# Second attention: a pair's scores as two 64-row tiles from unpadded keys, in place of two full contractions over zero-padded keys

### What is the reference?

```
x = x + layernorm(attention_1(layernorm(x)))          # 16 heads of 8
h = layernorm(layernorm(x), ln_g, ln_b)
q, k, v = (h @ Wq), (h @ Wk), (h @ Wv)                # split in H = 16 heads of DH = 64
q = l2norm(q) * q_scale
k = l2norm(k) * k_scale
logits = einsum('bhid,bhjd->bhij', q, k) * 10.0
attn = softmax(where(causal, logits, -1e9))
out = einsum('bhij,bhjd->bhid', attn, v) ... @ Wo
h = layernorm(out, ln_g, ln_b)
moe = sum over 8 experts of softmax(h @ gate_w + gate_b) * (gelu(h @ w1 + b1) @ w2 + b2)
x = x + layernorm(layernorm(moe, ln_g, ln_b))
```

### What was edited?

One tile of keys with both heads' rows takes the place of the padded one, and VectorE writes it with one 128-row operation in place of two of 64 rows. Both heads' scores are computed in one place, where head 0's were: head 0's and head 1's first block, then head 0's and head 1's second block, each contracting over the head's own 64 rows. Both wait for the maxima of the pair before. The clearing of the padded tile is left out.

```diff
-        kpair = sb("kpair", [P, 2, 2, S])
+        khat = sb("khat", [P, 2, S])
...
-            def b_scores(b, p, t, first):
-                h = 2 * p + t
-                if t == 0:
-                    pe.wait_ge(b_k, b * NP + (p + 1))
-                if h >= 2 or not first:
-                    pe.wait_ge(b_m, b * H2 + (h - 1))
-                nc.tensor.matmul(S2[t][:, 0:P], qTs[:, p % 2, 0:P], kpair[:, p % 2, t, 0:P], start=True, stop=True)
-                nc.tensor.matmul(S2[t][:, P:3 * P], qTs[:, p % 2, P:2 * P], kpair[:, p % 2, t, :],
-                                 start=True, stop=True).then_inc(b_s, 1)
+            def b_scores(b, p, first):
+                pe.wait_ge(b_k, b * NP + (p + 1))
+                if p >= 1 or not first:
+                    pe.wait_ge(b_m, b * H2 + 2 * p)
+                rows = [slice(t * D2, (t + 1) * D2) for t in range(2)]
+                for t, r in enumerate(rows):
+                    nc.tensor.matmul(S2[t][:, 0:P], qTs[r, p % 2, 0:P], khat[r, p % 2, 0:P], start=True, stop=True)
+                for t, r in enumerate(rows):
+                    nc.tensor.matmul(S2[t][:, P:3 * P], qTs[r, p % 2, P:2 * P], khat[r, p % 2, :],
+                                     start=True, stop=True).then_inc(b_s, 1)
...
-                    b_scores(b, p, 0, first)
+                    b_scores(b, p, first)
                     if turn:
                         b_turn_probs(*back(b, p, 1), 0, first and p == 1)
                     if ahead:
                         b_project_v(ab, ap, first and p < 3)
                     if ahead:
                         b_project_qk(ab, ap)
-                    b_scores(b, p, 1, first)
...
-            link0(nc.vector.memset(kpair[:, :, :, :], 0.0))
-
...
-                for t in range(2):
-                    r = slice(t * D2, (t + 1) * D2)
-                    last = nc.vector.tensor_tensor(kpair[r, p % 2, t, :], QK2[p % 2][r, S:2 * S], rr[r, p % 2, 1, :], ALU.mult)
-                last.then_inc(b_k, 1)
+                nc.vector.tensor_tensor(khat[:, p % 2, :], QK2[p % 2][:, S:2 * S], rr[:, p % 2, 1, :], ALU.mult).then_inc(b_k, 1)
```

### Where does the old version spend its time?

The page is one execution under the profiler, slowest core; times in us unless marked ns, Lnnn a source line. Parts: engine busy times, 40 slices in busy tenths (PEclk is TensorE's granted clock), DMA queues, the critical chain, the costliest instruction groups (busy, mean ns, idle before and its releaser), DMA issues.

```text
span 1589.1 us, 35004 instructions
## 1 busy us (share of the span) xinstructions
PE 1486.4 (94%) x10596; PEld 1181.2 (74%) x10596; DVE 1053.2 (66%) x4391; ACT 1071.5 (67%) x2890; POOL 303.4 (19%) x360
## 2 busy tenths in 40 slices
PE   2888898888799999999999999999899999999995
PEld 1666666666577777777777777777689998999995
DVE  2888988888677777777877777777514424442444
ACT  1888888888688777787877787778544434443442
POOL 3011001102333332222322332333300000000000
PEclk7899999999899999999999999999999999999998
DMA  4544443445200000000000000000000000000000
GB/s 90 61 52 51 45 55 50 48 54 117 74 1 1 0 0 0 0 0 0 0 0 0 0 0 0 0 0 1 1 1 7 0 7 7 7 0 7 7 7 7
DMA packets 45128, 30.08 MB, mean 19 GB/s; under 512 B 2412, under 2 KB 42662, under 8 KB 45094
## 3 DMA queue, kind: packets, MB, share of 16 engines
q1 hardware_dynamic: 45094, 29.67, 12.4%
HBM read 21.27 MB, written 8.39 MB: 19 GB/s over the span
## 4 chain that ended last, share of the span: by engine, by line
PE 35%; issue 34%; POOL 12%; DVE 7%; DMA 6%; ACT 3%; SPq 2%; POOLq 1%; DVEq 0%; ACTq 0%
PE bank L729 14%; PE bank L717 11%; POOL shared L317 11%; DMA work<-qk_parts 5%; PE bank L466 2%; ACT shared L809 2%; PE bank L481 2%; PE bank L456 2%; DVE nmax L1037 2%; SPq L241 2%; DMA qk_parts<-shared 1%; DVE bst L970 1%; DVE hTres L1010 1%; ACT hTres L788 1%; PE bank L501 1%
## 5 line engine op out<-in xcount | busy, mean ns | idle before, releaser
L949 ACT ACTIVATE work<-bank,vcols 128x512 f32<-128x512 f32 x256 | 172.4, 688 | 209.7 <-PE bank L717 207.8
L317 POOL TENSOR_TENSOR shared<-shared,rblk 128x384 f32<-128x384 f32 x256 | 211.9, 828 | 516.4 <-DVE rblk L1139 516.4
L809 ACT ACTIVATE shared<-bank,nmax 128x256 f32<-128x256 f32 x512 | 216.1, 486 | 41.4 <-DVE nmax L1037 40.5
L729 PEld LDWEIGHTS bank<-w_sb,work 128*128 128x128 f32 x2048 | 237.2, 192 | 5.1
L729 PE MATMUL bank<-w_sb,work 128*128 128x128 f32 x2048 | 237.6, 275 | 0.0
L1230 DVE SCALAR_TENSOR_TENSOR acc<-bank,gch,acc 128x128 f32<-128x128 f32 x224 | 63.1, 344 | 237.5 <-PE bank L729 237.1
L1037 DVE TENSOR_REDUCE nmax<-bank 128x2 f32<-128x512 f32 x256 | 174.7, 683 | 54.9 <-PE bank L456 54.6
L466 PE MATMUL bank<-ident,shared 128*128 128x128 f32 x1024 | 164.3, 285 | 9.8 <-ACT hTres L788 9.4
L1144 DVE COPY shared<-bank 128x384 f32<-128x384 f32 x256 | 140.3, 548 | 32.9 <-PE bank L612 32.1
L876 ACT ACTIVATE shared<-shared,nmax 128x128 f32<-128x128 f32 x256 | 102.7, 401 | 74.7 <-DVE nmax L1132 73.1
L603 PE MATMUL bank<-kpair,qTs 128*128 128x256 f32 x512 | 152.9, 380 | 0.0
(11 more groups left out here) (157 smaller groups left out, 2886.3 us busy)
## 6 DMA issues: line engine op xcount, KB each, us to landing
work<-qk_parts SPq DMA_DIRECT2D x192, 64.0 KB
qk_parts<-shared SPq DMA_DIRECT2D x16, 384.0 KB, 2.5
xres<-in_L_attn_x SPq DMA_DIRECT2D x4, 512.0 KB, 5.6
fin<-in_L_ffn_w SPq DMA_DIRECT2D x8, 256.0 KB, 2.6
out<-fin SPq DMA_DIRECT2D x8, 256.0 KB, 2.3
wq_sb<-in_L_ffn_Wq SPq DMA_DIRECT2D x1, 512.0 KB
wk_sb<-in_L_ffn_Wk SPq DMA_DIRECT2D x1, 512.0 KB
wv_sb<-in_L_ffn_Wv SPq DMA_DIRECT2D x1, 512.0 KB
```

The lines of the kernel that those rows point to most:

```text
L317: nc.gpsimd.tensor_tensor(pr, pr, rblk[:, p % 2, t, :].unsqueeze(2).broadcast_to([P, 3, P]), ALU.mult).then_inc(b_pn, 1)
L729: last = nc.tensor.matmul(EB[e % 2][:, i * P:(i + 1) * P], hid[:, e % 2, c, i * P:(i + 1) * P], w2_sb[:, e * FC + c, :], start=(c == 0), s ...
L809: last = nc.scalar.activation(prob[:, k % 4, i, :], SB[score_bank(k)][:, i * S:(i + 1) * S], ACT.Exp, bias=nmax[:, k % 4, i:i + 1], scale=1.0)
L949: nc.scalar.activation(hid[:, e % 2, c, :], HB[c][:, :], ACT.Gelu_apprx_tanh, bias=vcols[:, R_B1 + e * FC + c:R_B1 + e * FC + c + 1], scal ...
```

### What were the times without the change?

| what | value |
|---|---|
| median of 3 runs | 1587.68 us (1578.72 to 1589.3) |
| span of the profiled execution | 1589.1 us |
| busy over the span: PE, DVE, ACT, POOL | 94%, 66%, 67%, 19% |
| busy in the 100 us from 900 us on: PE, DVE, ACT, POOL | 100.00, 77.31, 80.94, 30.45 us |
| granted TensorE clock in these 100 us | 1.00 |
| L863 in the 200 us from 800 us on (once in a pair) | 36 times |
| L868 and L870 in these 200 us | 687 and 631 ns each |
| L1121 (keys, 64x256, twice in a pair) | 256 times, 417 ns each |

### Did it help?

Change in run time: +0.37%.

The kernel took 1591.41 us (median of 20 runs, 1584.89 to 1598.83) against 1584.68 us for the kernel before (20 runs, 1577.0 to 1589.3): a ratio of 1.0037, 95% interval 1.0021 to 1.0053. It became slower by 0.37%, about 6 us (3 to 8 us by the interval); the two medians lie 6.7 us apart.

What follows compares the result with a forecast made beforehand. The prediction took a closed loop through ScalarE, about 5.2 us a pair, as the second attention's limit, not TensorE. Of a possible 55 us it granted 0.05 us a pair, 6 us in all: 1582 us, range 1552 to 1604.

Steps and rivals of the forecast that it cites:

- The mechanism of the prediction: Second attention, between L593 and L622: TensorE would reach the wait for ScalarE's value copy L863 earlier and wait longer.
- the row halves overlap: Head scores in 64-row halves overlap as L622's column halves do; if not, 28 us slower, 1616 us (slower by over 1%: 0.17).
- 0.43 was put: Scores of a pair on TensorE, about 1.3 us: overlapping row halves gain 0.43 us, or 55 us over 128 pairs.
- I grant about 0.05 us a pair, 6 us in all: Second attention: gain left from pairs where TensorE came last and from the drain of the last sequence.
- The path through ScalarE was taken as unchanged: Only without overlap would head 0's second block end 0.22 us later and delay L876, adding 28 us over 128 pairs.
- weights already wait for L863 in 28 of 36 pairs, 8.7 us together: Waits of the kernel before, between L593 and L622, cited as evidence that TensorE's saving would go into waiting.
- the loop through ScalarE: Second attention: L593, norms, head 0's exponentials, copy L863, L622, next L593; the whole turn of about 5.2 us.
- VectorE's freed 0.42 us a pair: One 417 ns VectorE operation fewer per pair, ahead of head 1's maxima and exponentials, which have slack.

### Why was the prediction right and wrong?

**The main cause.** In the kernel before, two limits of the second attention lay close together: TensorE's own work (5.09 us in a plain turn), and, some 0.2 us shorter (an estimate: the copy ended at 3.64 us of the turn, and the matmuls that need it started at 3.90), the path through ScalarE from the squares' matmul to the copy of the projected values that TensorE needs before it multiplies probabilities and values. The change shortens the first to 4.79 us and makes the second 0.2 us longer, and the turn now ends with the second, at 5.07 us. With the change, TensorE stands idle 0.26 us in each pair until that copy is done. The proof is the pair of runs in which ScalarE was relieved of half a microsecond of exponentials per pair on this path (one block's exponentials were left out): with the change a sequence of 8 pairs fell to 42.75 us and the kernel to 1553.24 us (from 45.05 us and 1587.88 with the same order of waits and all exponentials); without the change a sequence stayed at 45.17 us, against 45.23, and the kernel took 1584.98 us. The gain of the scores is real, some 32 us, but it could not be had while the copy came when it did. That the kernel became slower, and not only no faster, comes from two smaller losses: about 0.36 us a sequence in two of its eight turns, and 2.9 us in the expert stage (both below).

**The mechanism of the prediction** (TensorE comes earlier to ScalarE's copy, so the saving of the scores is lost to a longer wait) held with the change, and so did its condition that the row halves overlap: in a plain turn (one without an extra epilogue) TensorE's own work fell from 5.09 to 4.79 us, 0.30 us a pair where 0.43 was put. The scores themselves save 0.46 us (a pair's take 0.86 us in place of twice 0.66). Of that, 0.10 goes to a later start: the first scores begin 0.95 us after the squares' matmul in place of 0.86. Another 0.06 goes to the turning of probabilities behind them. Both weight loads, which before began while the matmuls ahead were streaming, now begin only with their own matmuls. The Trainium skill's page "TensorEngine Tiling (Array Packing)", section Tiling Modes, says that changing the tiling mode drains the engine. The rows agree with that, with about 0.1 us at the start.

**The step that failed** is "I grant about 0.05 us a pair, 6 us in all", the little that was to be gained in spite of the longer wait. Plain turns gained 0.02 us, two turns of each sequence lost 0.17 to 0.19 us, the second attention lost 2.4 us in all and the expert stage 2.9 us. Three terms were missing.

- The path through ScalarE was taken as unchanged unless the halves did not overlap. They overlap, and still head 0's second block starts 0.20 us later: 0.09 for the later start, 0.11 because head 1's first block is issued ahead of it. Head 0's maxima, its exponentials and the copy all move by 0.19 to 0.20 us. This took the slack that the path had, so plain turns gained 0.02 us and not 0.2 (an estimate: the slack) or 0.3 (TensorE's saving). That 0.02 lies near the forecast 0.05 is luck: the prediction saw neither the slack of 0.2 us nor the delay of 0.2 us, and the two cancel. This term is read from the traces; an order with both of head 0's blocks first was not run.
- In the turns of pairs 0 and 1, which reach back to the sequence before, TensorE started 0.24 us after the copy's end in place of 0.05, where two more waits stand behind the one for the copy. Before, TensorE came there 0.26 us after the copy anyway. With the wait for the copy put last, the two turns fell from 5.28 and 5.26 to 5.07 us and the stretch of the second attention from 715.3 to 710.7 us, below the 712.9 of the kernel before. What the sequencer does in these 0.19 us was not seen, and the order of the waits is only part of it: other turns with the first order lost nothing, and in the last sequence the second order cost 0.1 us a turn.
- The expert stage lost 2.9 us over seven chunks. VectorE's program had become 25 instructions shorter (one key operation in each of 24 unrolled pairs, and the clearing), and it then stood idle 1.6 to 1.8 us at the start of each round of the stage's two-chunk loop but the first. With the two key operations and the clearing put back, all chunks took 52.34 us again and the packets of the instruction queue fell from 33 to 17. In all eight kernels that were traced, every second chunk was slow where VectorE had one key operation a pair, and none where it had two. The Trainium skill's page "Runtime: NRT & Kernel Launch", section Instruction fetch mechanics, says that a taken branch to code outside the two pages at hand must wait until that code is fetched. The extra packets and the idle time near the head of the loop agree with that, though no run here shows the fetch itself.

**The evidence that was over-read** was "weights already wait for L863 in 28 of 36 pairs, 8.7 us together" (L863 is the copy). In a plain turn the copy had been done for 0.26 us when the weight load and the matmuls began. With the copy half a microsecond earlier (the kernel before with a block's exponentials left out), the weight load stood idle just as long, 11.1 us in 36 pairs against 11.4, and a sequence fell only from 45.23 to 45.17 us. So, but for the turn that gave these 0.06 us, the 8.7 us were no wait for the copy. The prediction took the loop through ScalarE for the limit of the kernel before; it was TensorE's own work, and the loop became the limit only with the change.

VectorE's freed 0.42 us a pair bought nothing, as forecast: with the two key operations put back a sequence took the same 45.43 us. The two small losses were each taken back alone (1587.88 us, ratio 0.9997, with the reordered waits; 1589.28 us, ratio 1.0010, with the key operations and the clearing put back; each interval includes one). Both together were not run.

### What carries over to other kernels?

When an engine is busy throughout, ask what the next limit is and how far away it lies before counting its saved time as gained; here it lay some 0.2 us below the old one (an estimate), in a turn of 5.09 us, and the change itself moved it up to 0.02 below. A wait of the weight load is not yet a wait of TensorE: look for the row of the matmul itself, and whether the copy that the row names had long been done. Where work of two items is put side by side, see which of them the next engine needs first. The order of the waits ahead of one instruction can matter; here the wait that ends last did better behind the others in one place and worse in another, so try it.

### What did the runs show of the hardware?

- Two 64-row score matmuls over different partitions, into different banks, overlap: a head's first block took 0.22 us to the start of its second, two heads' first blocks together 0.33 us; a pair's scores took 0.86 us from the first of them to the next matmul in place of about 1.3 (twice 0.66).
- A VectorE program shorter by 25 instructions made a later, untouched loop slower by 0.8 to 1.1 us in every second chunk. The same happened in the run with the reordered waits, whose VectorE program was as short (53.17 to 53.28 us), and in no kernel with the longer program.
- An idle time that the profile puts down to a copy need not be a wait for it: some 0.3 us of the weight load in each pair stayed when the copy came half a microsecond earlier. It lies where the matmuls change from the form `128*128` to `128*64`; that this change causes it was not tried.
